# A two-FFN, one-attention kernel: where ScalarE applies its norms, which slots TensorE's small work sits in, and in what order the inputs are loaded

## The edit

ScalarE's first half of a norm (`post_act(act, i, 0)`) moves from ahead of a step's gates to behind them. In `PERIOD` three pieces go to other slots and the halves of `g1` become one. SyncE loads the two small vectors and block 0 first, then the three recurrent weights (on a semaphore of their own, `u_in`), the other six, the rows (`r_in`) and block 1. VectorE no longer waits for ScalarE's two functions ahead of block 0's norm, makes its first tables in the first program block, and the second part of its tables is cut in two, the latter half after step 2.

```diff
--- before.py
+++ after.py
@@ -137,12 +137,12 @@
 
 PERIOD = {0: ([], [(2, "g3abcd")], [], [(1, "ln2_late")]),
           1: ([(2, "gt0")], [(3, "ta4ab"), (1, "lc2")], [(3, "ta4cd")], [(2, "gt1"), (2, "inv1"), (1, "apply")]),
-          2: ([(3, "ta5ab")], [(3, "ta5cd")], [(3, "ta6ab")], [(3, "ta6cd"), (1, "lt0"), (2, "inv2")]),
-          3: ([(1, "lt1"), (1, "square")], [(3, "ta7ab")], [(3, "ta7cd"), (2, "al")], [(1, "v01"), (2, "inv3")]),
+          2: ([(3, "ta5ab")], [(3, "ta5cd")], [(3, "ta6ab")], [(1, "lt0"), (2, "inv2")]),
+          3: ([(3, "ta6cd"), (1, "lt1"), (1, "square")], [(3, "ta7ab")], [(3, "ta7cd"), (2, "al")], [(1, "v01"), (2, "inv3")]),
           4: ([(1, "v23"), (1, "sums")], [(1, "rms")], [(2, "tt0")], [(2, "tt1"), (1, "key")]),
-          5: ([(1, "keys")], [(2, "ta0ab")], [(2, "ta0cd")], [(-1, "ln1")]),
-          6: ([(1, "kt0"), (2, "ta1ab")], [(2, "ta1cd"), (1, "km0")], [(2, "ta2ab")], [(2, "ta2cd"), (1, "kt1"), (-1, "lc1")]),
-          7: ([(1, "g0ab"), (-1, "ap0")], [(1, "g0cd")], [(1, "g1ab"), (-1, "ap1")], [(1, "g1cd"), (1, "km1")])}
+          5: ([(1, "keys")], [(2, "ta0ab")], [(2, "ta0cd")], [(2, "ta1ab"), (-1, "ln1")]),
+          6: ([(1, "kt0"), (2, "ta1cd")], [(2, "ta2ab"), (1, "km0")], [(2, "ta2cd")], [(1, "kt1"), (-1, "lc1")]),
+          7: ([(1, "g0ab"), (-1, "ap0")], [(1, "g0cd")], [(1, "g1abcd"), (-1, "ap1")], [(1, "km1")])}
 CLOSE = ([(2, "ta3ab")], [(2, "ta3cd")], [(1, "g2ab")], [(1, "g2cd")])
 S_PIECES = (4, 5)
 GRAMS = ("g0", "g1", "g2", "g3")
@@ -939,7 +939,7 @@
                     for part in range(3):
                         pieces(dve, b, PERIOD[t][part], prep_dve, solve_dve)
                     ff.dve_step(dve, b, t)
-                    if b.n == 0:
+                    if b.n == 0 and t > 0:
                         tables_dve(dve, t)
                     pieces(dve, b, PERIOD[t][3], prep_dve, solve_dve)
                 pieces(dve, b, CLOSE[1], prep_dve, solve_dve)
@@ -1234,7 +1234,6 @@
                 new, nxt = starting(i)
                 if s is not None:
                     hop_act(act, s)
-                post_act(act, i, 0)
                 if t == 0 and f is not None:
                     if i == SECOND:
                         act.wait_ge(ff.h_full, 4 * NB)
@@ -1247,6 +1246,7 @@
                     state_act(act, s)
                 if f is not None:
                     f.act_step(act, b, t, (1,))
+                post_act(act, i, 0)
                 if done is not None:
                     for j in (2, 3) if old is ff else range(4):
                         old.act_h(act, done, j)
@@ -1298,6 +1298,7 @@
                         f.dve_h(dve, b, j)
 
         def second_pool(pool):
+            pool.wait_ge(r_in, 16)
             for i in range(JOIN, END):
                 post_pool(pool, i)
                 for part in range(4):
@@ -1345,15 +1346,15 @@
                 sp.wait_ge(o_out[p], 16 * (NB // 2))
 
 
-        w_in, v_in, id_z, id_d, cs, ca, cu = (sem(f"set_{s}") for s in
-                                                  ("w_in", "v_in", "id_zero", "ident", "vec", "act", "uc"))
+        w_in, u_in, v_in, r_in, id_z, id_d, cs, ca, cu = (sem(f"set_{s}") for s in
+                                                              ("w_in", "u_in", "v_in", "r_in", "id_zero", "ident", "vec", "act", "uc"))
 
         spread3 = [inv_cols[:, k * P:(k + 1) * P] for k in range(3)]
 
         def tables_dve(dve, t):
 
             if t == 0:
-                link = Link(dve, cs, 1)
+                link = Link(dve, cs, 0)
                 link(dve.tensor_scalar(sc[:, 2:3], sc[:, 0:1], -1.0 / HD, 1.0 / HD, ALU.mult, ALU.add))
                 link(dve.tensor_copy(lam_p[:, 0:1], sc[:, 0:1]))
                 link.wait()
@@ -1390,6 +1391,7 @@
                 link(dve.tensor_tensor(unit16, unit[0], unit[1], ALU.add))
                 link(dve.tensor_tensor(w_sel, unit[0], unit[1], ALU.add))
                 link.wait()
+                dve.wait_ge(r_in, 16)
                 link(dve.tensor_tensor(w_sel, w_sel, rowv[:, 3, 0:HD], ALU.mult))
                 link.wait()
                 link(dve.tensor_reduce(w_key[:, 0:1], w_sel, AX.X, ALU.add))
@@ -1399,6 +1401,8 @@
                 link(dve.tensor_scalar(w_mask, mask4, w_key[:, 1:2], None, ALU.mult))
                 link.wait()
                 link(dve.scalar_tensor_tensor(out=w_x, in0=mask[:, 0:1], scalar=w_key[:, 1:2], in1=mask[:, 1:2], op0=ALU.mult, op1=ALU.add))
+            elif t == 2:
+                link = Link(dve, cs, TAB_OPS + C + 13)
                 link(dve.memset(zbd, 0.0))
                 link.wait()
                 link(dve.tensor_copy(zbd[64:128, 0:C, :], ident[64:128, 64:128].unsqueeze(1).to_broadcast([64, C, 64])))
@@ -1442,14 +1446,17 @@
         with nc.Block() as block:
             @block.sync
             def _(sp):
-                for p in range(2):
-                    for j in range(4):
-                        sp.dma_start(xt[p][:, 2 * j:2 * j + 2, :], x_v[p][:, 2 * j:2 * j + 2, :]).then_inc(x_in[p], 16)
+                sp.dma_start(lanev[:], lanes).then_inc(v_in, 16)
                 sp.dma_start(colv[:], cols).then_inc(v_in, 16)
-                sp.dma_start(lanev[:], lanes).then_inc(v_in, 16)
-                sp.dma_start(rowv[:], rows.rearrange("(o r) d -> o r d", o=1).to_broadcast([P, 4, D])).then_inc(v_in, 16)
-                for w in range(9):
+                for j in range(4):
+                    sp.dma_start(xt[0][:, 2 * j:2 * j + 2, :], x_v[0][:, 2 * j:2 * j + 2, :]).then_inc(x_in[0], 16)
+                for w in (UF, UI, UC):
+                    sp.dma_start(wt[:, w], weights[w].rearrange("(k p) m -> p k m", p=P)).then_inc(u_in, 16)
+                for w in (WF, WI, WC, WO, WS, UO):
                     sp.dma_start(wt[:, w], weights[w].rearrange("(k p) m -> p k m", p=P)).then_inc(w_in, 16)
+                sp.dma_start(rowv[:], rows.rearrange("(o r) d -> o r d", o=1).to_broadcast([P, 4, D])).then_inc(r_in, 16)
+                for j in range(4):
+                    sp.dma_start(xt[1][:, 2 * j:2 * j + 2, :], x_v[1][:, 2 * j:2 * j + 2, :]).then_inc(x_in[1], 16)
 
             @block.gpsimd
             def _(pool):
@@ -1460,7 +1467,7 @@
 
             @block.scalar
             def _(act):
-                act.wait_ge(v_in, 48)
+                act.wait_ge(v_in, 32)
                 nc.scalar.activation(sc[:, 0:1], lanev[:, 0:1], ACT.Sigmoid).then_inc(ca, 1)
                 nc.scalar.activation(sc[:, 1:2], lanev[:, 1:2], ACT.Tanh).then_inc(ca, 1)
                 ff.act_apply(act, Block(0), range(8))
@@ -1469,8 +1476,8 @@
             @block.tensor
             def _(pe):
 
-                pe.wait_ge(w_in, 16 * 9)
-                pe.wait_ge(v_in, 48)
+                pe.wait_ge(u_in, 16 * 3)
+                pe.wait_ge(v_in, 32)
                 for g, u in enumerate((UF, UI, UC)):
                     for m in range(KT):
                         for k in range(KT):
@@ -1479,12 +1486,14 @@
                 mm.then_inc(cu, 1)
                 pe.wait_ge(id_d, 1)
                 ff.pe_front(pe, Block(0), range(4))
+                pe.wait_ge(w_in, 16 * 6)
 
             @block.vector
             def _(dve):
-                dve.wait_ge(ca, 2)
                 prep_dve(dve, 0, "ln1")
                 prep_dve(dve, 0, "lc1")
+                dve.wait_ge(ca, 2)
+                tables_dve(dve, 0)
                 dve.wait_ge(cu, 1)
                 dve.tensor_tensor(bias0[:], ps[0][:, 0:3 * KT].rearrange("p (g m) -> p g m", m=KT),
                                   colv[:, 0:3, :], ALU.add).then_inc(cs, 1)
```

## The program it belongs to

```python
x = x + 0.5 * ffn(layernorm(x))
x = x + attn(layernorm(x))
x = x + 0.5 * ffn(layernorm(x))

def ffn(x):                       # the recurrence runs over axis 0, so 8 steps,
    c = in_c                      # with the 1024 tokens as its batch
    for xt in x:
        ft = sigmoid(xt @ wf.T + c @ uf.T + bf)
        it = sigmoid(xt @ wi.T + c @ ui.T + bi)
        gt = tanh(xt @ wc.T + c @ uc.T + bc)
        c = ft * c + it * gt
    return tanh(x @ wo.T + c @ uo.T + bo)

def attn(x):                      # 16 heads of 16, gated delta rule over the tokens
    s = x @ W.T
    k = rmsnorm(x by head) * k_norm_w
    v, beta = -s, -(tanh(eta_raw) * (1 - lam) / 16)       # lam = sigmoid(lam_logit)
    for each token t:             # S is 16 x 16 for every batch element and head
        S = lam * S
        S = S + beta * outer(k_t, v_t - k_t @ S)
        o_t = k_t @ S
    return layernorm(s + o) * o_norm_w + o_norm_b
```

## Baseline

| | before |
|---|---|
| time, median of 3 runs | 1448.78 us (1444.2 to 1451.89) |
| the profiled execution's own time | 1437.1 us |
| its span | 1435.3 us |
| TensorE busy | 1298.4 us, 90% |
| VectorE, ScalarE, GpSimd busy | 877.4 us, 666.4 us, 273.0 us |
| mean granted TensorE clock | 0.972 |
| chain that ended last | PE 63%, DVE 20%, ACT 10%, issue 5% |

### Profiler output for the unedited kernel

The page is one execution under the profiler, slowest core; times in us unless marked ns, Lnnn a source line. Parts: engine busy times, 40 slices in busy tenths (PEclk is TensorE's granted clock), DMA queues, the critical chain, the costliest instruction groups (busy, mean ns, idle before and its releaser), DMA issues.

```text
span 1435.3 us, 58092 instructions
## 1 busy us (share of the span) xinstructions
PE 1298.4 (90%) x25763; PEld 1182.9 (82%) x25763; DVE 877.4 (61%) x2147; ACT 666.4 (46%) x1623; POOL 273.0 (19%) x350
## 2 busy tenths in 40 slices
PE   4999999999999999898998989899999898979797
PEld 4989898988989798787878878888888787978686
DVE  2556796868868676577759756744535454644422
ACT  2244544444444445544663554545555554554432
POOL 0022111131211211113303500501304031131300
PEclk9999999999999999999999999899999999989999
DMA  4010102111111222242233224215333141412000
GB/s 139 1 59 31 52 26 76 63 62 63 61 61 63 94 66 88 67 137 70 71 106 105 66 65 159 75 48 165 94 96 90 46 149 55 143 49 94 1 30 30
DMA packets 72378, 108.36 MB, mean 75 GB/s; under 512 B 12352, under 2 KB 49472, under 8 KB 70080
## 3 DMA queue, kind: packets, MB, share of 16 engines
q1 hardware_dynamic: 72128, 104.65, 22.6%
HBM read 53.74 MB, written 50.86 MB: 73 GB/s over the span
## 4 chain that ended last, share of the span: by engine, by line
PE 63%; DVE 20%; ACT 10%; issue 5%; DVEq 0%; ACTq 0%
PE ps L445 33%; PE ps L512 8%; PE ps L868 6%; PE ps L1058 4%; ACT gates L462 3%; ACT zbd L1092 3%; PE ps L675 3%; DVE ln_bn L83 2%; PE ps L1075 2%; PE ps L704 2%; DVE prod L790 2%; DVE inv L793 2%; ACT ffn_rows L107 2%; PE ps L405 2%; DVE hs L526 1%
## 5 line engine op out<-in xcount | busy, mean ns | idle before, releaser
L445 PE MATMUL ps<-cst,wt 128*128 128x128 f32 x2688 | 355.0, 284 | 8.1 <-DVE cst L490 6.4
L445 PEld LDWEIGHTS ps<-cst,wt 128*128 128x128 f32 x2688 | 321.8, 195 | 20.2 <-DVE cst L490 7.4
L445 PE MATMUL ps<-ffn_rows,wt 128*128 128x128 f32 x2304 | 303.2, 283 | 16.8 <-ACT gates L462 7.3
L445 PEld LDWEIGHTS ps<-ffn_rows,wt 128*128 128x128 f32 x2304 | 279.8, 196 | 28.0 <-issue 13.5
L462 ACT ACTIVATE gates<-ps,colv 128x128 f32<-128x128 f32 x448 | 127.2, 366 | 208.8 <-PE ps L445 208.8
L484 DVE TENSOR_TENSOR fc<-gates,cst 128x256 f32<-128x256 f32 x112 | 56.3, 503 | 266.1 <-ACT gates L462 265.8
L1161 POOL TENSOR_TENSOR ffn_rows<-ffn_rows,rowv 128x256 f32<-128x256 f32 x64 | 52.2, 850 | 393.8 <-DMA ffn_rows<-x_scratch 393.8
L445 PE MATMUL ps<-kg_rows,wt 128*128 128x128 f32 x768 | 101.1, 287 | 14.1 <-ACT gates L462 9.7
L868 PE MATMUL ps<-inv_cols,kv 32*32 32x32 f32 x8192 | 100.2, 195 | 12.4 <-issue 7.6
L868 PEld LDWEIGHTS ps<-inv_cols,kv 32*32 32x32 f32 x8192 | 84.7, 106 | 32.4 <-issue 12.9
L512 PE MATMUL ps<-wt,ffn_rows 128*128 128x256 f32 x384 | 97.4, 397 | 14.5 <-ACT gates L462 11.3
(11 more groups left out here) (123 smaller groups left out, 1799.0 us busy)
## 6 DMA issues: line engine op xcount, KB each, us to landing
xs_scratch<-xs_out SPq DMA_DIRECT2D x32, 512.0 KB, 3.5
xsb<-xs_scratch SPq DMA_DIRECT2D x256, 64.0 KB
ffn_rows<-x SPq DMA_DIRECT2D x32, 256.0 KB, 3.7
x_scratch<-ffn_rows SPq DMA_DIRECT2D x32, 256.0 KB, 2.8
kg_scratch<-kg_rows SPq DMA_DIRECT2D x32, 256.0 KB, 2.8
kgb<-kg_scratch SPq DMA_DIRECT2D x256, 32.0 KB, 2.2
e_scratch<-e SPq DMA_DIRECT2D x256, 32.0 KB
ffn_rows<-e_scratch SPq DMA_DIRECT2D x8, 1024.0 KB
```

The costliest lines, as they stand in the source:

```text
L445: mm = pe.matmul(banks[g][:, col:col + P], wt[:, w, k, m * P:(m + 1) * P], rhs, start=(x in (0, FI)), stop=(k == KT - 1 and (t == 0 or x > ...
```

## Expected

TensorE's path was taken to bound all three changed stages. From 1448.8 us, 9.5 for the start, 6 for the tables, 25 for the norms and 0 for the slots came off: 1408 us, range 1394 to 1426.

## On the chip

The edit saved 4.0% of the run time.

| | before | after |
|---|---|---|
| time, median of 3 runs | 1448.78 us (1444.2 to 1451.89) | 1390.59 us (1386.27 to 1391.93) |
| ratio to before | | 0.9595, 95% interval [0.9542, 0.9647] |
| the profiled execution's own time, span | 1437.1 us, 1435.3 us | 1390.59 us, 1388.8 us |
| TensorE busy | 1298.4 us, 90% | 1288.5 us, 93% |
| mean granted TensorE clock | 0.972 | 0.975 |

The forecast was 1408 us, 1394 to 1426. The profiled execution of the kernel before was 11.7 us under its own median, so the two traces differ by 46.5 us and not by 58.2; what follows places those 46.5. One later execution, of the changed kernel with its slots put back, took 1595.68 us at a granted clock of 0.748, where its other three took 1389.72 to 1391.45; it is a slow run and is left out of the ratios.

A forecast was written before the change was run, and what follows sets the result against it.

The forecast's parts named there:

- The start: Ahead of the first step: with vectors and block 0 loaded first, it begins near 19.5 us, 9.5 us less.
- The tables: Steps 0 to 4: tables, cut up, fit the 4 us between two of VectorE's turns; 6 us less.
- The slots: Pieces in PERIOD: the evened slots move no work off TensorE; 0 us.
- The norms: Second half: gates ahead of ScalarE's norm come 4 us sooner; 25 of TensorE's 33.6 us of waiting saved.
- The strongest way to slower: Norms feeding GpSimd's rows and next block: 16 first halves end 3.4 us later, 55 us back, 1488 us; slower 0.02.

## Looking back

### Why the prediction fell short

The forecast was 1408 us, a gain of 40.5. In the runs made side by side the gain splits so: the new order of loads and tables took 1447.91 us to 1433.46 (14.5 us), the norms behind the gates took that to 1391.38 (42.1 us), and the new slots made it 1393.67 (2.3 us back, within noise). Below, steps are numbered 0 to 127 over both FFNs, eight to a block.

**The start.** It was forecast that block 0 would be in place at 7 us, the recurrent weights at 10, and the first step would begin near 19.5 us, 9.5 us earlier than before. In the first trace block 0 came at 7.70 us, the weights at 9.87, and the first step began at 20.87 instead of 29.1 us, 8.2 earlier. The order of events was right and the size somewhat too large: in five later traces with the new loads the state of step 0 was 4.4 to 6.2 us ahead.

**The tables.** It was forecast that the tables, cut up, would fit between VectorE's turns and save 6 us between steps 0 and 4. They saved 6.1 to 6.6 us in each of the six traces. That was right. The start and the tables alone made the kernel 14.5 us faster, with an interval of 7 to 29 us, where 15.5 had been forecast; part of the agreement is chance, as the start was worth less in most traces.

**The slots.** They were forecast at 0. The changed kernel took 1393.67 us with them and 1391.38 us without them. The time was right.

**The norms: the step that failed.** The prediction named the right waits (TensorE's for gates that ScalarE makes only after the norm) and the right cure, but sized this term at 25 us, "about 3 for each of 8 blocks". Moving ScalarE's first half of the norms behind the gates, and nothing else, took the kernel from 1447.91 to 1401.83 us, 46.1 us; on top of the changed start and tables it was worth 42.1. This is the main cause of the measured outcome. The term was too small for two reasons.

First, a wait of TensorE was priced as its idle time alone. Over steps 80 to 127 (the second FFN's last six blocks) the idle time fell by 30.4 us, and the time of the very same 6928 products by another 15.2 us, from 399.15 to 383.91 us, because the granted clock rose from 0.97 to 1.00. In the kernel before, TensorE idled 4.21 us for the gates in step 108 and then ran 24 products in 5.49 us at a granted clock of 0.50, which is 1.2 of 2.4 GHz; they take 2.84 us otherwise. The prediction had priced exactly this for the tables, and left it out where the waits were many. Not every wait cost the clock: seven of the nine long ones for the gates did, and after one of 3.15 us in step 103 and one of 2.37 us in step 100 the granted clock stayed at 1.00.
The Trainium skill, "TensorE: Matmul & The Clock Gate", section "HAM oscillation — how this bites in real kernels", tells of the same pattern in a matmul kernel: its wait for data throttles the array again, and the next tile's products start slow. The trace agrees for seven of the nine waits, with 5.49 us for 2.84 behind one of them.

Second, 25 was less than the idle time there was. The waits for the gates came to 33.6 us, and 28.7 of them went. They were not one to each of 8 blocks but nine long ones: five at the second FFN's norm, 17.3 us, and four at the attention's, 13.1 us. With the second FFN's norm alone put back ahead of the gates the kernel took 1420.59 us, some 31 us more than the change, and the five waits at it were back. With the attention's alone put back it took 1402.09 us, some 9 us more, and the four waits at it were back; these 9 us lie within overlapping intervals.

**What was given back.** Not foreseen was a loss of 17.4 us between steps 59 and 72 of the trace. Part of it comes from the moved attention's norm: it releases GpSimd's rows later, and they fall on VectorE's chain for the keys, whose operations then take 0.68 to 0.84 us instead of 0.23 to 0.29. With that norm put back ahead, the two steps concerned, 61 and 69, fell from about 20 to 16 us. Another part appears only with the new slots and that norm behind the gates together: 218.8 to 223.7 us for steps 59 to 72, beside 212.9 with the old slots and 204.7 with the new slots and the norm ahead. And some of it is variation: with slots and norms both as before, two traces took 206.2 and 210.4 us.
The Trainium skill, "SBUF — State Buffer", section "Who interferes with whom", says that a VectorE instruction with two SBUF inputs contends with a GpSimd instruction that reads SBUF. The trace agrees: 0.84 us beside GpSimd's additions, 0.29 without them, for VectorE's product of `rms` with itself. An operation with one tensor input stretched as well, `hs<-rms` from 0.23 to 0.68 us.

**The strongest way to slower** was that what hangs on the norms would end 3.4 us late 16 times, for 55 us. (Its 1488 us also gives up the 25 us gained; with those kept it would be 1463.) In the second FFN's last blocks it did not happen: in step 103 ScalarE made the gates at 1180.33 us, VectorE had the coefficients at 1182.5, ScalarE began the norm at 1183.71, and TensorE meanwhile had 3.62 us of output products and then waited 0.30 us for the norm. A later norm did cost time in steps 61 and 69, but through GpSimd's rows beside VectorE's chain.

**What stays open.** The traces differ by 46.5 us, the medians by 58.2. The kernel before varied from 1437.42 to 1461.85 us over its later runs and was profiled at 1437.1; in which steps its other executions lost the rest can't be read from one trace. So the 46.1 us that the moved norms give alone are 36.3 between the two traces. The same holds for the start alone: 14.5 us faster by the medians, but its trace had lost its lead by step 104. Why TensorE ran step 60 at a mean granted clock of 0.72, in 20.7 us, with the new slots and the norm behind the gates, and at 0.91, in 17.8 us, with the same slots and the norm ahead, after waits of 6.03 and 5.7 us, is open.

### What to carry to other kernels

Where one engine serves both a recurrence and side work, issue the recurrence's operations first in each step; the side work's own inputs may be late, and then the recurrence waits for them too. Price a wait of TensorE by its idle time and by the slower products behind it: here 30.4 us of idle time came with another 15.2, though two waits of nine cost nothing beyond themselves. When side work moves, look at what it releases, and against which chain of small operations that will now run.

### What was not expected of the hardware

Chains of small VectorE operations stretched three to four times beside a stream of GpSimd additions, though GpSimd has no share in the chain that ended last: from 0.17 to 0.65 us for operations of 8 elements a partition, while GpSimd's took 0.69 to 0.73 each. That made the coefficients late in the kernel before, and the keys late in the one after.

The start varied between executions of one and the same order of loads: at step 4 six traces with the new order led by 10.6 to 14.8 us. And a wait of 6.03 us in place of 3.93 was followed by a step of 20.7 in place of 16.8 us, at a mean granted clock of 0.72 in place of 0.91, while one of 5.7 us, in the kernel with the attention's norm ahead of the gates, was followed by 17.8 us at 0.91. The length of a wait alone doesn't tell what comes behind it.
